# The TTT scan of a two-layer decoder kernel: elementwise products on head lanes replaced by small matmuls on token lanes

## What was changed

A lane of the scan becomes one token of one sequence and one of two head halves (4 sequences x 2 halves x 16 tokens), with the features of 16 heads along the free axis. `lay_keys` (ScalarE) lays the keys of a chunk in block-diagonal form, `turn_keys` (TensorE) transposes them and `keep_rows` (ScalarE) copies them, scaled, out of PSUM. The model is kept in PSUM as sums of full blocks; `mask_model` (VectorE) copies it out and zeroes what belongs to other heads. `outputs` multiplies keys with the masked model in sixteen small matmuls and adds the bias by two wide ones, the second of them over a running sum of the gradients that VectorE adds up in SBUF. `update` adds to the model by sixteen small matmuls over 32 rows. The gradients are stored by DMA into `g_pairs` after each chunk, instead of turned by TensorE. The targets and rates (`lanes`) are projected with tokens on the rows, stored to DRAM and loaded back in the new layout before the scan begins; the keys' own DRAM round trip is gone. GpSimd keeps only the casts of the bias and the memsets, which grow by k_bd, w_middle and g_sum. In the third block the operands are indexed in the new order of heads, and a small product of GpSimd per sequence (`w_now`) is gone, as the middle model is kept in block form.

```diff
+
...
+                    def store_gradients(n):
+                        for X in range(2):
+                            sp.wait_ge(grads_ready[X], n + 1)
+                        half, row = n // MIDDLE, n % MIDDLE * C
+                        for b4 in range(NG):
+                            for q in range(QQ):
+                                lane = (b4 * QQ + q) * C
+                                sp.dma_start(g_pairs[q * HT + row:q * HT + row + C, half, b4::NG, q, :],
+                                             g_now[lane:lane + C, n % SLOTS_G].rearrange("p x (g e) -> p (x g) e", e=LN)).then_inc(g_stored[n % SLOTS_G], 16)
...
+                    def lay_keys(X, n):
+                        need(act, z_ready[X], n - 1)
+                        for q in range(QQ):
+                            rows = slice(q * P // QQ, (q + 1) * P // QQ)
+                            for c in range(DH):
+                                src = k_feat[rows, c, X * 1024:(X + 1) * 1024].rearrange("p (b t) -> p b t", t=T)[:, :, n * C:(n + 1) * C]
+                                ins = nc.scalar.copy(k_bd[rows, X, n % 2, c, :, :, q, :].rearrange("p g b t -> p (g b) t"), src)
+                        ins.then_inc(keys_laid[X], 1)
+
+                    def keep_rows(X, n):
+                        act.wait_ge(rows_turned, 2 * n + X + 1)
+                        need(act, model_ready[X], n - 1)
+                        nc.scalar.mul(k_rows[:, X, n % 2].rearrange("p c b f -> p (c b f)"), rows_ps[:], neg_last[:]).then_inc(rows_copied, 1)
...
+                    def turn_keys(X, n):
+                        pe.wait_ge(keys_laid[X], n + 1)
+                        need(pe, rows_copied, 2 * n + X)
+                        for c in range(DH):
+                            for g in range(2):
+                                at = (c * 2 + g) * P
+                                ins = nc.tensor.transpose(rows_ps[:, at:at + P], k_bd[:, X, n % 2, c, g].rearrange("p b q t -> p (b q t)"), keep["ident"][:])
+                        ins.then_inc(rows_turned, 1)
+
+                    def outputs(X, n):
+                        need(pe, z_copied[1 - X], n + X)
...
+                        for g in range(2):
+                            for c in range(DH):
+                                for b4 in range(NG):
+                                    at = (g * DH + c) * (P // QQ)
+                                    nc.tensor.matmul(z_ps1[b4 * 32:(b4 + 1) * 32, X, at:at + P // QQ], k_bd[:, X, n % 2, c, g, b4].rearrange("p q t -> p (q t)"),
+                                                     model[:, X, b4 * 256 + at:b4 * 256 + at + P // QQ], start=False, stop=False, skip_group_check=True)
+                        need(pe, sum_kept[X], n)
+                        nc.tensor.matmul(z_ps1[:, X], neg_lane[:], g_sum[:, X].rearrange("p b e -> p (b e)"), start=False, stop=True, skip_group_check=True).then_inc(z_ready[X], 1)
+
+                    def update(X, n):
+                        pe.wait_ge(grads_ready[X], n + 1)
+                        pe.wait_ge(rows_copied, 2 * n + X + 1)
+                        for g in range(2):
+                            for c in range(DH):
+                                at = (g * DH + c) * (P // QQ)
+                                for b4 in range(NG):
+                                    rows = slice(b4 * 32, (b4 + 1) * 32)
+                                    ins = nc.tensor.matmul(w_ps[:, b4, X, at:at + P // QQ], k_rows[rows, X, n % 2, c, g, :], g_now[rows, n % SLOTS_G, X, at:at + P // QQ],
+                                                           start=False, stop=True, skip_group_check=True)
                         ins.then_inc(model_ready[X], 1)
...
+                        for X in range(2):
+                            s = 2 * n + X
+                            update(X, n)
+                            if s < latent.SLOTS:
+                                need(pe, fill_copied, min(s, FILLS))
+                                latent.tensor(pe, s)
+                            turn_keys(X, n + 1)
+                            outputs(X, n + 1)
+                            if s < FILLS:
+                                fill(s)
...
+                    def mask_model(X, n):
+                        if n == 0:
+                            dve.wait_ge(started, 1)
+                        need(dve, model_ready[X], n)
+                        need(dve, z_ready[X], n)
+                        if n == MIDDLE + 1:
+                            dve.wait_ge(middle_kept, X + 1)
+                        per = P // QQ
+                        tt(model[:, X].rearrange("p (b n f) -> p b n f", b=NG, f=per), w_ps[:, :, X].rearrange("p b (n f) -> p b n f", f=per),
+                           own_head[:].unsqueeze(1).unsqueeze(1).to_broadcast([P, NG, NG, per]), ALU.mult).then_inc(masked_ready[X], 1)
+
...
-                           per_g(coef[:, X]).unsqueeze(3).to_broadcast([P, XG, C, HD]), ALU.mult).then_inc(grads_ready[X], 1)
-                        dve.wait_ge(grads_ready[X], n + 1)
...
+                        order(stt(rows(gx), wide(sums[:, X, 0]), -1.0 / HD, rows(gx), ALU.mult, ALU.add))
+                        need(dve, g_stored[n % SLOTS_G], 16 * NG * QQ * (n // SLOTS_G))
+                        tt(rows(g), rows(gx), wide(coef[:, X]), ALU.mult).then_inc(grads_ready[X], 1)
+                        if n < NC - 1:
+                            dve.wait_ge(grads_ready[X], n + 1)
+                            need(dve, sum_kept[X], n)
+                            if n == MIDDLE:
+                                dve.wait_ge(fill_ready, BIAS_AT[X] + 1)
+                            total = g_sum[:, X].rearrange("p b e -> p (b e)")
+                            tt(total, total, g, ALU.add).then_inc(sum_kept[X], 1)
+
+                    mask_model(0, 0)
+                    mask_model(1, 0)
                     for n in range(NC):
```

More of the change, by code:

```diff
@@ L2008, in test_time_training @@
+                lane_stored, lane_loaded = [sem(f"lane_stored{g}") for g in range(NG)], sem("lane_loaded")
                 block = inner.enter_context(nc.Block())
[L2010 to L2011 removed]
+                JOBS = [(job, g, i) for g in range(NG) for job, n in (("k", DH), ("lane", NG)) for i in range(n)]
@@ L2013, in _ @@
+                PER = DH + NG
+                keys_by = lambda j: sum(JOBS[i][0] == "k" for i in range(j))
+                lanes_by = lambda j: j - keys_by(j)
                 @block.sync
@@ L2074, in _ @@
                             if job == "k":
[L2075 to L2079, removed]
+                                ins = nc.tensor.matmul(acc[:, j % BANKS, :], w_kv[:, half, i * P:(i + 1) * P], keep["xT"][:, half, g * 512:(g + 1) * 512], start=begins, stop=ends)
+                            else:
+                                b = g * NG + i
+                                ins = nc.tensor.matmul(acc[:, j % BANKS, 0:QQ * LANE], keep["xT"][:, half, b * T:(b + 1) * T], w_lane[:, half].rearrange("p q e -> p (q e)"), start=begins, stop=ends)
                         ins.then_inc(proj_ready, 1)
@@ L2099, in _ @@
+                    for g in range(NG):
+                        for i in range(DH):
+                            j = g * PER + i
+                            act.wait_ge(proj_ready, j + 1)
+                            nc.scalar.copy(k_feat[:, i, g * 512:(g + 1) * 512], acc[:, j % BANKS, :]).then_inc(proj_copied, 1)
+                        sigmoids(g)
+                    act.wait_ge(set_, 1)
+                    nc.scalar.activation(unused[:], eps[:], ACT.Sqrt)
                 @block.vector
@@ new lines, in _ @@
+                    ins.then_inc(w_ready, 1)
+                    order(tt(add_row[:, :, 0:LN], gammas, rows_in[:, D:2 * D].rearrange("p (q f) -> p q f", q=QQ), ALU.mult))
+                    for g in range(NG):
+                        for i in range(NG):
+                            j = g * PER + DH + i
+                            dve.wait_ge(proj_ready, j + 1)
+                            tt(by_token[:, g * NG + i].rearrange("p q e -> p (q e)"), acc[:, j % BANKS, 0:QQ * LANE], add_row[:].rearrange("p q e -> p (q e)"), ALU.add).then_inc(sum_ready, 1)
@@ new lines, in test_time_training @@
+                started, rows_turned, rows_copied, chain = sem("started"), sem("rows_turned"), sem("rows_copied"), sem("scan_chain")
+                g_stored = [sem(f"g_stored{n}") for n in range(SLOTS_G)]
+                middle_kept, w_stored, w_fetched, x_loaded = sem("middle_kept"), sem("w_stored"), sem("w_fetched"), sem("x_loaded")
+                latent = LatentMerge(nc, keep, io, lambda s: acc)
+                QUERIES = NG * DH
+                BIAS_AT = (2 * MIDDLE - 2, 2 * MIDDLE - 1)
@@ L2181, in _ @@
-                    sp.wait_ge(w_stored, 16 * (NH * PARTS + 1))
-                    sp.dma_start(w_feat[:], w_dram.rearrange("(n h) (k o) -> (h k) n o", h=H // DH, o=HD)).then_inc(w_fetched, 16)
```

(93 more changed lines are left out.)

406 lines of the change are left out of this document (164 added, 242 removed).

## The computation

```python
def step(carry, x):
    W1_s, b1_s = carry
    xq, xk, xv, eta_mb = x
    Z1 = xk @ W1_s + b1_s
    grad = _ln_fused_l2_bwd(Z1, xv - xk, ln_w, ln_b)
    Attn1 = jnp.tril(xq @ xk.swapaxes(-1, -2))
    b1_bar = b1_s - jnp.tril(eta_mb) @ grad
    Z1_bar = xq @ W1_s - eta_mb * Attn1 @ grad + b1_bar
    last_eta = eta_mb[:, :, -1, :, None]
    W1_new = W1_s - (last_eta * xk).swapaxes(-1, -2) @ grad
    b1_new = b1_s - jnp.sum(last_eta * grad, axis=-2, keepdims=True)
    out = xq + _ln(Z1_bar, ln_w, ln_b)
    return ((W1_new, b1_new), out)
```

## Baseline

| quantity | before |
|---|---|
| median of the timed runs | 1271.97 us (1271.1 to 1273.47) |
| profiled execution | 1265.68 us, span 1263.9 us |
| TensorE busy / VectorE busy / ScalarE busy / GpSimd busy, whole span | 1133.7 / 908.6 / 565.4 / 261.0 us |
| mean granted TensorE clock | 0.973 of full speed |
| stretch 60 to 140 us (in the scan) | TensorE 74.70, VectorE 75.30, ScalarE 15.57, GpSimd 0.00 us busy of 80; clock 1.00 |
| stretch 140 to 232 us (in the scan) | TensorE 86.51, VectorE 80.43, ScalarE 18.69, GpSimd 0.91 us busy of 92; clock 0.96 |
| stretch 260 to 420 us (third block) | TensorE 149.73, VectorE 136.15, ScalarE 72.75, GpSimd 33.23 us busy of 160 |

### One profiled run, no edit

One profiled execution on the slowest core, in us unless ns is written; L12 is line 12 of the kernel. 1 busy time (PEld: TensorE's weight loads), 2 busy tenths in 40 slices (PEclk: granted clock), 3 DMA queues, 4 the chain that ended last, 5 costly groups with the idle time before them and its releaser, 6 DMA issues. The chain is left out here.

```text
span 1263.9 us, 23937 instructions
## 1 busy us (share of the span) xinstructions
PE 1133.7 (90%) x8865; PEld 728.0 (58%) x8880; DVE 908.6 (72%) x2118; ACT 565.4 (45%) x1513; POOL 261.0 (21%) x338
## 2 busy tenths in 40 slices
PE   9799999899997999879898997779999999889975
PEld 3577888677763333335455555657777776344432
DVE  1799988589995878847988498854458778843325
ACT  4111112345433666746445243527777776232212
POOL 5000000022221111130542211130000000147752
PEclk9899989999998999999999999999999999989987
DMA  8011122300001242206000000229000000649556
GB/s 249 15 46 55 54 67 69 102 3 2 2 2 51 76 125 80 76 18 130 1 1 1 1 2 2 84 70 325 30 18 19 29 18 22 174 140 282 88 116 263
DMA packets 82847, 91.92 MB, mean 73 GB/s; under 512 B 25616, under 2 KB 66086, under 8 KB 82470
## 3 DMA queue, kind: packets, MB, share of 16 engines
q1 hardware_dynamic: 74332, 77.43, 20.5%
q0 software_dynamic: 6272, 9.25, 4.0%
q10 hardware_dynamic: 2128, 3.71, 0.8%
HBM read 68.00 MB, written 21.84 MB: 71 GB/s over the span
## 5 line engine op out<-in xcount | busy, mean ns | idle before, releaser
L401 DVE TENSOR_REDUCE gqa_x_slots<-gqa_scores 128x8 f32<-128x1024 f32 x64 | 78.4, 1226 | 29.4 <-PE gqa_scores L288 20.5
L1571 DVE TENSOR_REDUCE mla_neg_max<-mla_scores 128x8 f32<-128x1024 f32 x32 | 39.2, 1225 | 76.8 <-PE mla_scores L1436 51.3
L1518 ACT ACTIVATE mla_probs<-mla_scores,mla_neg_max 128x128 f32<-128x128 f32 x256 | 90.1, 388 | 0.0
L358 ACT ACTIVATE gqa_expT<-gqa_scoresT 128x1024 f32<-128x1024 f32 x64 | 65.5, 1023 | 48.2 <-PE gqa_scoresT L309 48.2
L309 PE MATMUL gqa_scoresT<-gqa_x_slotsT,gqa_keys 32*128 32x512 f32 x256 | 72.6, 639 | 10.4 <-issue 4.2
L2253 PE MATMUL ttt_z_ps<-ttt_prod,ident 128*128 128x256 f32 x288 | 70.1, 400 | 8.7 <-DVE ttt_prod L2329 8.7
L288 PE MATMUL gqa_scores<-gqa_keys_bd,xT 32*128 32x512 f32 x256 | 72.5, 663 | 2.7 <-DVE gqa_x_slots L401 1.4
L2253 PEld LDWEIGHTS ttt_z_ps<-ttt_prod,ident 128*128 128x128 f32 x288 | 54.8, 198 | 21.7 <-DVE ttt_prod L2329 14.6
L1426 PE MATMUL mla_q_ps<-xT,mla_merged_home 128*128 128x128 f32 x512 | 64.3, 280 | 1.6 <-PEq L63 1.6
L2260 PE MATMUL ttt_w_ps<-ttt_prod,ttt_neg_ident 128*128 128x144 f32 x448 | 59.2, 292 | 5.0 <-DVE ttt_prod L2362 5.0
L1426 PEld LDWEIGHTS mla_q_ps<-xT,mla_merged_home 128*128 128x128 f32 x512 | 61.2, 196 | 2.0 <-issue 1.8
(11 more groups left out here) (461 smaller groups left out, 2708.6 us busy)
## 6 DMA issues: line engine op xcount, KB each, us to landing
moe_w_gu<-in_moe_w_gu SPq DMA_DIRECT2D x24, 384.0 KB, 5.2
gqa_keys_bd<-in_gqa_keys_bd SPq DMA_DIRECT2D x16, 512.0 KB, 3.3
moe_w_dn<-in_moe_w_down SPq DMA_DIRECT2D x24, 192.0 KB, 5.8
moe_sums<-moe_zeros SPq DMA_DIRECT2D x2, 2176.0 KB, 11.7
xT<-in_x_feat SPq DMA_DIRECT2D x4, 512.0 KB, 7.4
ttt_k_by_head<-ttt_k_feat SPq DMA_DIRECT2D x8, 256.0 KB, 4.5
ttt_k_seq<-ttt_k_by_head SPq DMA_DIRECT2D x4, 512.0 KB, 5.2
x_tok<-in_mla_woT SPq DMA_DIRECT2D x8, 256.0 KB, 3.2
```

The source lines that it names most:

```text
L358: nc.scalar.activation(expT[:, k % 2, 2 * u:2 * u + 2, :], scoresT[:], ACT.Exp, scale=HD ** -0.5).then_inc(exp_ready, 1)
L401: nc.vector.tensor_reduce(x_slots[:, b % 2, :, c * NJ + 2 * half:c * NJ + 2 * half + 2, HD].rearrange("p g j -> p j g"), scores[:, of].rea ...
L1518: ins = nc.scalar.activation(probs[:, k % NB, e, i, :], scores[:, k % 2, e, i, :], ACT.Exp, bias=neg_max[:, k % 2, e, i:i + 1], accum_out= ...
```

## Expected

VectorE was taken to bound the kernel where the change acts. The scan at 143 us instead of 185 gives 42 us less, 9 us is given back, the tail about even: net about 34 us less, 1238 us, range 1220 to 1259.

## Measured

| | before | after |
|---|---|---|
| median of the timed runs | 1271.53 us (1268.27 to 1273.47, four runs) | 1250.43 us (1246.78 to 1251.33) |
| profiled execution | 1265.68 us, span 1263.9 us | 1251.33 us, span 1249.5 us |
| TensorE / VectorE / ScalarE / GpSimd busy | 1133.7 / 908.6 / 565.4 / 261.0 us | 1064.5 / 852.7 / 583.7 / 261.8 us |
| mean granted TensorE clock | 0.973 | 0.946 |

What follows compares the result with a forecast made beforehand.

Steps and rivals of the forecast that it cites:

- the 42 forecast: Scan: fifteen steps would take 143 us in place of 185, thus 42 us less.
- VectorE bounds the scan: Scan before: VectorE busy for nearly all of 12.31 us per chunk, 6.3 us products and about 6.7 us gradient chain.
- VectorE's new price: Scan after: masking pass about 1.23 us, running sum about 0.42 us, VectorE alone about 8.6 us per step of a group.
- Ten microseconds per step in the first ten: Scan's first ten steps: 10 us each, with TensorE as rival and the fill adding nearly 2 us.
- the way to end slower that the forecast named: Scan: small matmuls don't overlap, 0.56 us each, 18 us per step, kernel about 1400 us; chance of slower 0.07.
- 8.6 us in the last five: Scan's last five steps: 8.6 us each, the time VectorE alone would need.
- Nine microseconds given back: After the last projection: token rows' DRAM round trip costs 9 us; the earlier key trip hid behind later projections.
- The tail is about even: Tail: transposes and copies are traded for eight stores, at about even cost.
- The later stage computes the same sizes, so nothing there: Later stage after the scan: same sizes computed, so no change in time.

## Looking back

### Why the prediction was right about the direction, and which steps missed

**Faster, by less than forecast.** The forecast was 34 us less (1238 us, range 1220 to 1259), the measurement 21 us less (1250.43 us), inside the range. The main cause of the gain is the scan: its fifteen steps take 132.9 us instead of 185.4. A step went from 12.31 to 8.11 us where nothing disturbs it. Of the 52.6 us between them some 33 were lost around the scan. That the number fell inside the range is in part luck: the scan gave 10 us more than the 42 forecast, and its surroundings took 24 us more than the 9 forecast. With the scan as forecast and the losses as measured, the sum would have been 1263 us, outside the range.

**"VectorE bounds the scan": the step that failed, although the forecast built on it came out.** The forecast put the old step of 12.31 us down to VectorE's work alone. VectorE's time did fill it, but a row of waits through one step was equally long: gradient chain 6.8 us, first products 0.85, TensorE's sum of the products 4.2, square on ScalarE 0.45. The last three in the timeline of the kernel before, with the update products (L2362) that fill VectorE's time meanwhile:

```profile
121.30 2.88 DVE L2329 TENSOR_TENSOR ttt_prod<-ttt_k_seq,ttt_w_ps 128x256 f32<-128x256 f32 x6
122.11 4.22 PE L2253 MATMUL ttt_z_ps<-ttt_prod,ident 128*128 128x256 f32 x18 [1.03 <-DVE ttt_prod L2329]
124.09 2.76 DVE L2362 TENSOR_TENSOR ttt_prod<-ttt_k_seq,ttt_g_seq 128x576 f32<-128x576 f32 x4
126.36 0.38 ACT L2210 ACTIVATE ttt_sq<-ttt_z_ps 128x256 f32<-128x256 f32 x1 [4.70 <-PE ttt_z_ps L2253]
```

With a quarter of the products (1.4 us per step) taken from VectorE alone in the kernel before, the step stayed at 12.31 us and the kernel at 1268.28 us against 1268.18 us. Fewer products on VectorE would by themselves have brought nothing. The new kernel cuts the row as well: the sum of 4.2 us gives way to output matmuls of 1.3 us, and the masking pass, which asks for the next model, stands in the middle of the other group's chain, so that they run beneath it. With that one pass moved behind the chain, and everything else as in the new kernel, it took 1299.77 us, more than before the change; TensorE's granted clock, which fell to 0.73 there, has a share in that. So the place of the work is needed. That its shortness is needed too is read from the two timelines: no run put the old, longer work in the new place.

**VectorE's new price: right.** The masking pass was put at 1.23 us and took 1.22; the running sum at 0.42 us and took 0.43. The step was put at 8.6 us and took 8.11. The sums behind 8.6 don't close, though: 6.3 us of products and 6.7 us of chain are 13.0 and not 12.31 (the products of a step are busy for 2.88 + 2.76 = 5.6 us), and 6.7, 1.23 and 0.42 are 8.35. Adding three products (1.4 us) per step to the new kernel made the step 9.63 us and the kernel 1266.42 us, so VectorE paces it now.

**"Ten microseconds per step in the first ten", paced by TensorE: too much.** They took 85.7 us instead of 100, and VectorE paced them. On TensorE the update was estimated at 2 to 4 us, and took 1.1; the outputs with both wide matmuls at 2.5 us, and took 1.3 and 0.6; the transposes at 1.1 us, and took 0.6. The estimate had taken the price of a full-height matmul for tiles of 32 rows or 32 columns. Full-height records of the latent merge overlap at 138 ns each, these tiles at 37 and 24 ns. So the way to end slower that the forecast named, small matmuls without overlap at 18 us per step, didn't come either. This mis-sized term is 14.3 us; the last five steps took 4.2 us more than forecast, and together that makes 132.9 us for the scan instead of 143. The Trainium skill, page "TensorE: Matmul & The Clock Gate", section "Part 3: Packing small matmuls — row/col tiling", says that small matmuls addressed to different parts of the array run at the same time; the trace agrees, with those 37 ns per record where a single record takes 287 ns from start to end.

**"8.6 us in the last five": too little, 47.2 us instead of 43.** One late step took 12.7 us and the next 9.8. The timeline of the kernel after shows why:

```profile
161.79 5.56 SPq L2205 DMA_DIRECT2D ttt_g_pairs<-ttt_g_now  x8
168.47 0.52 SPq L716 DMA_DIRECT2D x_tok<-in_mla_qrT  x1
...
171.47 0.47 SPq L716 DMA_DIRECT2D x_tok<-in_mla_wq  x1
...
175.51 0.86 PE L747 MATMUL ttt_scan_acc<-x_tok 64*96 64x64 f32 x8 [2.92 <-issue]
...
184.68 0.42 DVE L2408 TENSOR_REDUCE ttt_var<-ttt_sq 128x32 f32<-128x256 f32 x1 [4.48 <-ACT ttt_sq L2266]
```

The queue that loads the weights of the latent merge (the side work that TensorE does between the steps) now issues eight gradient stores per chunk (5.6 us) ahead of them. TensorE idled 2.92 us before the merge's matmuls. They and the outputs behind them then ran slowly (granted clock 0.67 from 179 to 189 us), so VectorE idled 4.48 us. That the stores are the reason was argued from the order of the queue; no run took them off it.

**"Nine microseconds given back" for the trip of the token rows (targets and rates) through DRAM ahead of the scan: too little, the largest miss.** The scan's block began 21.4 us later. Without the round trip through DRAM the block ended at 45.53 us instead of 58.71, so the trip alone cost 13.2 us. The timeline of the kernel after shows its last part:

```profile
36.70 7.71 SPq L2026 DMA_DIRECT2D ttt_by_token<-ttt_tokens_lanes  x2
48.08 3.62 SPq L2035 DMA_DIRECT2D ttt_lanes<-ttt_by_token  x8
58.71 0.56 SPq L716 DMA_DIRECT2D x_tok<-in_mla_qrT  x1
```

The last store is issued near 44 us, the eight loads behind it from 48.08, and they have landed at 58.7: two transfers one behind the other, at 141 GB/s (52 to 56 us) in pieces of 1152 bytes, with the engines of the core idle. The forecast had taken the 5.2 us of one load of before for a measure. The other 8.2 us are the projections: TensorE waited 3.68 us for weights that VectorE combines first, once its own loads have landed (12.35 us), ran slow after it (the first 16 records of these projections in 7.13 us, each later 16 in 4.04), and its last projection ended near 43 us instead of 36.2.

**"The tail is about even": it cost 4.4 us.** From the last gradient to the third block, the kernel before took 6.0 us for transposes and copies; the eight stores of the new kernel take 5.16 us to issue and 4.8 us each to land, 10.4 us in all.

**"The later stage computes the same sizes, so nothing there": 2.8 us missed.** The sizes are the same, but TensorE comes to it after 18.8 us without work: the last gradient chain gives it none, and then the stores are awaited. The timeline of the kernel after:

```profile
209.75 5.16 SPq L2205 DMA_DIRECT2D ttt_g_pairs<-ttt_g_now  x8
219.09 0.38 SPq L2488 DMA_DIRECT2D gqa_keys_bd<-in_gqa_keys_bd  x1
...
219.13 6.49 PE L118 MATMUL ttt_z_ps<-ttt_k_feat,ident 128*128 128x512 f32 x8 [18.78 <-PEq L2153]
```

These eight took 3.67 us before, 6.49 us now; the granted clock was 0.50 in the gap ahead of them. At the start of the scan the same happened (6.47 us for eight matmul records), and the way from the start of its block to the first gradient, which the forecast did not price, became 4.4 us longer. With TensorE kept busy until then they took 3.67 us and the first gradient came 2.8 us earlier, though the kernel's median, 1251.49 us, shows no gain.

### What to carry to other kernels

When an engine looks full for a whole step, add up the row of waits through one step too: if both are equally long, only a change that shortens both pays, and where in an engine's order the next input is asked for can decide as much as the amount of work: here moving one pass cost 49 us, and the whole change had brought 21. A gain in a loop is paid for at its ends: price every new layout trip through DRAM as store, landing, loads and landing in sequence, and look what hides it. Where matmul work is taken out, look at the granted clock before counting the gain: with half the summing matmuls left out of the kernel before, the matmuls that were left became slower, and the kernel took 26 us more.

### What the runs showed of the hardware

Leaving out half the summing matmuls made the kernel before 26 us slower: the granted clock fell from 1.00 to 0.87 between 60 and 140 us with TensorE busy 65.1 us of 80 instead of 74.7. In the kernel after it stayed 1.00 between 89 and 139 us at 41.4 us busy of 50. What decides between the two no run here shows. A lower clock costs nothing where TensorE isn't what the step waits for: with three more VectorE products per step in the new kernel, steps at a clock of 0.64 and of 1.00 took 9.61 and 9.63 us.

VectorE operations took longer while GpSimd worked. The timeline of the kernel after, where GpSimd splits the bias into parts:

```profile
146.02 1.16 POOL L2236 TENSOR_TENSOR ttt_bias_mid<-ttt_bias_mid,ttt_bias_parts 128x512 f32<-128x512 f32 x1
146.31 0.91 DVE L89 SCALAR_TENSOR_TENSOR ttt_spare_s<-ttt_rstd 128x32 f32<-128x32 f32 x1
...
147.93 1.21 POOL L2236 TENSOR_TENSOR ttt_bias_parts<-ttt_bias_mid,ttt_bias_parts 128x512 bf16<-128x512 f32 x1
148.16 1.53 DVE L2413 TENSOR_TENSOR ttt_xg<-ttt_zu,ttt_rstd 128x512 f32<-128x512 f32 x1
```

The first VectorE operation takes 0.91 us where it has 0.19 elsewhere and ends at 147.22, just after GpSimd's at 147.18; the second takes 1.53 us instead of 0.69 and ends at 149.69, 0.55 us after GpSimd's second at 149.14. The step was 10.55 us instead of some 8.1. The Trainium skill, page "SBUF — State Buffer", section "SBUF: two separate sides", says that a VectorE operation with two SBUF inputs and a GpSimd operation that reads SBUF hold a shared pair of ports exclusively, one waiting for the other's end. The ends of these operations fit it: 0.04 us behind GpSimd's for an operation of 0.19 us, and 0.55 us for one of 0.69. No run here took the GpSimd operations away.
